# One more weight unit kept in bf16, the store issued first, and a new order of unit loads

### What is the reference?

```python
x = x + attn(layernorm(x))
x = x + moe(layernorm(x))
# attn(x)
i, f, g = x @ Wi.T, x @ Wf.T, x @ Wg.T
gate = sigmoid(f)
o = scan(o = gate * o_prev + silu(i) * (1 - gate))
out = g * rsqrt(mean(g * g) + eps) * g_norm_weight * (o * sigmoid(o))
return out @ Wo.T
# moe(x): d_ff 1024
vals, idx = top_k(x @ router_w.T, 2); w = softmax(vals)
expert_out[e] = (silu(x @ w1[e]) * (x @ w2[e])) @ w3[e]
return sum over the two chosen experts of w * expert_out
```

### Which lines change?

- Unit one of experts 1 to 7 is converted to bf16 in DRAM too: 28 conversions in place of 21. Four are issued in each of the groups three to six (three before), and three during token tiles 0, 3 and 6 of the output projection. The expert stage reads unit one from there.
- The next expert's units are loaded in the order four, two, three, one.
- The store of the block before is issued ahead of all unit loads of a block, no longer behind unit one.
- The wait for the conversions moves behind the first three gathers.
- At the start the first slot's i and f matmuls are cut in pieces of 128 columns and set between the first transposes; a sigmoid runs on ScalarE ahead of the first norm.
- Router of the last token tile: ScalarE evicts both halves, where VectorE took the second. The first block's transposes need the parity offsets, and ScalarE evicts them ahead of its wait for the tables; the scratch tables have another place.
- In a block the second set of hidden transposes stands behind the third of the four output groups, no longer behind the second.

```diff
@@ -87,6 +87,7 @@
     xn_d = nc.dram_tensor("xn2", [L + PADROWS, DM], BF16).ap()
     w3c_d = nc.dram_tensor("w3c", [(NEXP - 1) * 2 * 128, 8192], BF16).ap()
     w2c_d = nc.dram_tensor("w2c", [(NEXP - 1) * 128, 8192], BF16).ap()
+    w1c_d = nc.dram_tensor("w1c", [(NEXP - 1) * 128, 8192], BF16).ap()
 
     cf_d = nc.inline_tensor(const_f32(), name="cf")
     cb_d = nc.inline_tensor(const_b16(), name="cb")
@@ -206,7 +207,7 @@
         ixr = [[tab("ixr%d%d" % (u, par), 4 + u * 2 + par, I32) for par in range(2)] for u in range(4)]
         ixc = [tab("ixc%d" % h, 12 + h, I32) for h in range(2)]
         poff = tab("poff", 14, I32)
-        S0 = WR0 + 8 * KB
+        S0 = XT0 + 32 * KB
         ge3 = at("ge3", S0, NBLK * 8, F32)
         gx3 = at("gx3", S0 + 1280, NBLK * 8, F32)
 
...
@@ -340,10 +341,15 @@
                 if i < 14:
                     e.dma_start(out=w3c_d[i * 128:(i + 1) * 128, :],
                                 in_=w3_d[(i + 2) * 128:(i + 3) * 128, :]).then_inc(cv[i % 4], 16)
-                else:
+                elif i < 21:
                     x_ = i - 13
                     e.dma_start(out=w2c_d[(x_ - 1) * 128:x_ * 128, :],
                                 in_=w12_d[(2 * x_ + 1) * 128:(2 * x_ + 2) * 128, 8192:16384]
+                                ).then_inc(cv[i % 4], 16)
+                else:
+                    x_ = i - 20
+                    e.dma_start(out=w1c_d[(x_ - 1) * 128:x_ * 128, :],
+                                in_=w12_d[2 * x_ * 128:(2 * x_ + 1) * 128, 0:8192]
                                 ).then_inc(cv[i % 4], 16)
 
             e.dma_start(out=ws[0][:, 0:2048], in_=wp_d[0][:, 0:2048]).then_inc(w0_ld[0], 16)
@@ -368,7 +374,7 @@
             for g in range(1, len(GROUPS)):
                 for m in GROUPS[g]:
                     wload(m)
-                for _i in range(2 if g == 1 else 3):
+                for _i in range(2 if g == 1 else 3 if g == 2 else 4):
                     conv(nconv)
                     nconv += 1
             e.wait_ge(p_g, SLOT[(3, 13)] + 1)
@@ -391,6 +397,8 @@
                 e.wait_ge(v_ve2, t + 1)
                 e.tensor_tensor(out=rst2[:, t:t + 1], in0=ve2[:, t:t + 1], in1=cf[:, C_MH:C_MH + 1],
                                 op=ALU.pow).then_inc(g_rst2, 1)
+                if t in (0, 3, 6):
+                    conv(25 + t // 3)
                 if t == 1:
                     e.wait_ge(a_xn2, 1)
                     e.wait_ge(y_st[0], 16)
@@ -407,8 +415,6 @@
                 if t == 12:
                     e.wait_ge(p_o, 48)
                     e.dma_start(out=cw[0][:], in_=w3_d[0:128, :]).then_inc(e0_ld[4], 16)
-            for i in range(4):
-                e.wait_ge(cv[i], 16 * (6 if i < 1 else 5))
             for i in range(2):
                 e.wait_ge(n_st[i], 128)
             e.wait_ge(z_st, 32)
@@ -448,12 +454,13 @@
                 e.wait_ge(y_st[i], 80)
             e.wait_ge(p_xb, 2)
             gather(2)
+            for i in range(4):
+                e.wait_ge(cv[i], 16 * 7)
             for b in range(NBLK):
                 if b >= 1:
                     e.wait_ge(p_d, 4 * b)
                     wget(cw[1][:], w3c_d, ixc[1], b, q_w1[b % 2])
-                    if b == NBLK - 1:
-                        scatter(b - 1)
+                    scatter(b - 1)
                 if b < NBLK - 1:
                     for u in range(4):
                         if u % 2 == 0:
@@ -461,9 +468,7 @@
                         else:
                             e.wait_ge(p_up, 2 * b + 1 + u // 2)
                         for par in range(2):
-                            wget(unit[par][u], w12u_d if u < 3 else w2c_d, ixr[u][par], b, q_u[u][b % 2])
-                        if u == 0 and b >= 1:
-                            scatter(b - 1)
+                            wget(unit[par][u], (w1c_d, w12u_d, w12u_d, w2c_d)[u], ixr[u][par], b, q_u[u][b % 2])
                     e.wait_ge(p_h0, b + 1)
                     wget(cw[0][:], w3c_d, ixc[0], b + 1, q_w0[(b + 1) % 2])
                     if b + 3 < NBLK:
@@ -490,20 +495,40 @@
                                       in_=xn[t % 4][:, kk * 128:(kk + 1) * 128], identity=ident)
                 ins.then_inc(p_xt, 1)
 
+            def first(t):
+                e.wait_ge(a_xt, 2 * t + 2)
+                for p, done in enumerate((p_i, p_f)):
+                    if t == 0:
+                        e.wait_ge(w0_ld[p], 16)
+                    for k in range(16):
+                        ins = e.matmul(out=ps[p][:, t * 128:(t + 1) * 128],
+                                       lhsT=ws[0][:, p * 2048 + k * 128:p * 2048 + (k + 1) * 128],
+                                       rhs=xT[0][:, k * 512 + t * 128:k * 512 + (t + 1) * 128],
+                                       start=(k == 0), stop=(k == 15))
+                    if t == 3:
+                        ins.then_inc(done, 1)
+
             for t in range(4):
                 xtrans(t, 0)
                 xtrans(t, 1)
-            for n, (c, m) in enumerate(SLOTS):
+                if t >= 1:
+                    first(t - 1)
+            first(3)
+            e.wait_ge(w_ld[0], 16)
+            for k in range(16):
+                ins = e.matmul(out=ps[2][:], lhsT=ws[0][:, 4096 + k * 128:4096 + (k + 1) * 128],
+                               rhs=xT[0][:, k * 512:(k + 1) * 512], start=(k == 0), stop=(k == 15))
+            ins.then_inc(p_g, 1)
+            xtrans(4, 0)
+            xtrans(4, 1)
+            for n, (c, m) in list(enumerate(SLOTS))[1:]:
                 b = n % 2
                 w = ws[m % 4]
                 bi, bf, bg = ps[3 * b], ps[3 * b + 1], ps[3 * b + 2]
                 if m == 0:
                     e.wait_ge(a_xt, 8 * (c + 1))
                 if c == 0:
-                    if m == 0:
-                        e.wait_ge(w0_ld[0], 16)
-                    else:
-                        e.wait_ge(w_ld[m % 4], 16 * (m // 4 + 1))
+                    e.wait_ge(w_ld[m % 4], 16 * (m // 4 + 1))
                 if n >= 2:
                     e.wait_ge(v_x1, n - 1)
                 for k in range(16):
@@ -520,16 +545,12 @@
                                        lhsT=gsq[c - 1][:, q * 128:(q + 1) * 128], rhs=one1,
                                        start=True, stop=True)
                     ins.then_inc(p_ss, 1)
-                if n == 0:
-                    e.wait_ge(w0_ld[1], 16)
                 if n >= 2:
                     e.wait_ge(a_sf, n - 1)
                 for k in range(16):
                     ins = e.matmul(out=bf[:], lhsT=w[:, 2048 + k * 128:2048 + (k + 1) * 128],
                                    rhs=xT[c][:, k * 512:(k + 1) * 512], start=(k == 0), stop=(k == 15))
                 ins.then_inc(p_f, 1)
-                if n == 0:
-                    e.wait_ge(w_ld[0], 16)
                 if n >= 2:
                     e.wait_ge(v_u, n - 1)
                     e.wait_ge(a_sq, n - 1)
@@ -558,11 +579,7 @@
                     ins.then_inc(p_tr, 1)
 
             def router_L(t):
-                if t < NT - 1:
-                    e.wait_ge(a_tr, 2 * (t + 1))
-                else:
-                    e.wait_ge(a_tr, 2 * t + 1)
-                    e.wait_ge(v_tr, 1)
+                e.wait_ge(a_tr, 2 * (t + 1))
                 if t == 0:
                     e.wait_ge(rw_ld, 16)
                     e.wait_ge(v_ssv, 4)
@@ -651,7 +668,7 @@
 
             xtr(0, 0)
             xtr(0, 1)
-            e.wait_ge(v_tab, 1)
+            e.wait_ge(v_poff, 1)
             off = offset(0)
             GA, UP, HT = ps[0], ps[1], ps[7]
             DN = [ps[2], ps[3], ps[4], ps[6]]
@@ -717,7 +734,7 @@
                                        start=(k == 0), stop=False)
                     if dc == 3:
                         ins.then_inc(p_h0, 1)
-                    if dc == 1:
+                    if dc == 2:
                         e.wait_ge(v_h, 2 * b + 2)
                         for k in range(4):
                             ins = e.transpose(out=psb[7][:, (4 + k) * 128:(5 + k) * 128],
@@ -937,9 +954,6 @@
             e.tensor_scalar(out=xn2[1][:, 1024:2048], in0=xb[3][:, 1024:2048], scalar1=rst2[:, NT - 1:NT],
                             scalar2=nmr2[:, NT - 1:NT], op0=ALU.mult, op1=ALU.add).then_inc(v_xn2, 1)
             place(NT - 2)
-            e.wait_ge(p_lg, NT - 1)
-            e.wait_ge(p_tr, 2 * NT)
-            e.tensor_copy(out=xn2T[:, 1024:2048], in_=psb[4]).then_inc(v_tr, 1)
             top2(NT - 1)
             place(NT - 1)
 
@@ -1002,8 +1016,8 @@
             small(e.tensor_copy(out=parf[:], in_=ebj[:]))
             small(e.tensor_tensor(out=t1[:], in0=t1[:], in1=jb[:], op=ALU.add))
             e.wait_ge(v_st, nst)
-            small(e.tensor_scalar(out=poff[:], in0=parf[:], scalar1=-40960.0, scalar2=40960.0,
-                                  op0=ALU.mult, op1=ALU.add))
+            e.tensor_scalar(out=poff[:], in0=parf[:], scalar1=-40960.0, scalar2=40960.0,
```

(17 more changed lines are left out.)

### What does the profiler show before the change?

How to read it: one execution, slowest core, us unless ns; L and a number is a source line. 1 busy time by engine, 2 the same in 40 slices (tenths; PEclk the granted TensorE clock), 3 DMA queues, 4 the chain that set the end, 5 groups by cost and what they waited for, 6 DMA issues and landing times.

```text
span 1935.6 us, 26542 instructions; the slowest of 8 cores (1922.3 to 1935.6 us)
## 1 busy us (share of the span) xinstructions
PE 1824.1 (94%) x9644; PEld 867.8 (45%) x9644; DVE 705.2 (36%) x1586; ACT 506.6 (26%) x748; POOL 527.6 (27%) x548
## 2 busy tenths in 40 slices
PE   4999999999999999999949999989998999999996
PEld 2444444444444444444424444444444444444443
DVE  4565444444444444555552222212222222122221
ACT  5454222222222223444421112111211212122111
POOL 1000000000000000000015455545554545455551
PEclk9999999999999999999969999999999999999998
DMA  9896999999998558756646879998999999954333
GB/s 248 214 161 84 137 131 125 126 131 118 125 134 92 112 132 222 203 176 220 166 109 139 148 209 164 236 166 222 166 235 163 244 174 223 172 153 77 66 64 57
DMA packets 82311, 302.03 MB, mean 156 GB/s; under 512 B 52752, under 2 KB 53008, under 8 KB 60560
## 3 DMA queue, kind: packets, MB, share of 16 engines
q0 software_dynamic: 72256, 239.84, 71.6%
q1 hardware_dynamic: 9936, 60.51, 8.8%
HBM read 1509.70 MB, written 111.67 MB: 838 GB/s over the span
## 4 chain that ended last, share of the span: by engine, by line
PE 76%; DMA 10%; issue 4%; DVE 4%; POOL 3%; another core or an unknown queue 2%; ACT 1%; SPq 0%; POOLq 0%; DVEq 0%; ACTq 0%
PE ps L510 11%; PE ps L528 11%; PE ps L537 11%; PE ps L602 8%; DMA ww<-w,ixr 7%; PE ps L702 6%; PE ps L676 6%; PE ps L736 6%; PE ps L685 5%; PE ps L667 5%; PE ps L715 4%; DMA ws<-wp 2%; PE ps L645 1%; POOL ww L426 1%
## 5 line engine op out<-in xcount | busy, mean ns | idle before, releaser
L426 POOL DMA_INDIRECT ww<-w,ixr x228 | 227.4, 997 | 223.8 <-PE ps L667 95.1
L510 PE MATMUL ps<-xT,ws 128*128 128x512 bf16 x1024 | 235.9, 384 | 3.7 <-DMA ws<-wp 2.6
L537 PE MATMUL ps<-xT,ws 128*128 128x512 bf16 x1024 | 232.2, 380 | 0.0
L528 PE MATMUL ps<-xT,ws 128*128 128x512 bf16 x1024 | 232.2, 380 | 0.0
L602 PE MATMUL ps<-wo,U 128*128 128x512 bf16 x1024 | 228.3, 379 | 0.0
L676 PE MATMUL ps<-ww,xTb 128*128 x624 | 149.7, 396 | 23.5 <-DMA ww<-w,ixr 19.5
L1188 ACT ACTIVATE sg<-ps 128x512 f32<-128x512 f32 x78 | 46.6, 597 | 454.4 <-PE ps L685 177.3
L510 PEld LDWEIGHTS ps<-xT,ws 128*128 128x128 bf16 x1024 | 101.1, 99 | 128.3 <-issue 5.9
L537 PEld LDWEIGHTS ps<-xT,ws 128*128 128x128 bf16 x1024 | 100.4, 98 | 121.4 <-issue 2.5
L528 PEld LDWEIGHTS ps<-xT,ws 128*128 128x128 bf16 x1024 | 99.9, 98 | 117.8 <-issue 2.2
L602 PEld LDWEIGHTS ps<-wo,U 128*128 128x128 bf16 x1024 | 98.3, 98 | 113.6
(11 more groups left out here) (178 smaller groups left out, 1814.7 us busy)
## 6 DMA issues: line engine op xcount, KB each, us to landing
w3c<-w POOLq DMA_DIRECT2D x14, 2048.0 KB, 53.1
ws<-wp POOLq DMA_DIRECT2D x15, 1536.0 KB, 32.3
xs<-x SPq DMA_DIRECT2D x16, 1024.0 KB, 16.1
xb<-x SPq DMA_DIRECT2D x16, 1024.0 KB, 5.7
y<-xb SPq DMA_DIRECT2D x16, 1024.0 KB, 4.1
w2c<-w POOLq DMA_DIRECT2D x7, 2048.0 KB, 60.0
wo<-wo POOLq DMA_DIRECT2D x4, 2048.0 KB, 13.9
ww<-w POOLq DMA_DIRECT2D x4, 2048.0 KB, 17.4
```

The lines of the kernel that those rows point to most:

```text
L426: e.indirect_dma_start(out=dst, out_offset=None, in_=src, in_offset=bass.IndirectOffsetOnAxis(ap=ix[:, b:b + 1], axis=0), bounds_check=las ...
L510: ins = e.matmul(out=bi[:], lhsT=w[:, k * 128:(k + 1) * 128], rhs=xT[c][:, k * 512:(k + 1) * 512], start=(k == 0), stop=(k == 15))
L528: ins = e.matmul(out=bf[:], lhsT=w[:, 2048 + k * 128:2048 + (k + 1) * 128], rhs=xT[c][:, k * 512:(k + 1) * 512], start=(k == 0), stop=(k = ...
L537: ins = e.matmul(out=bg[:], lhsT=w[:, 4096 + k * 128:4096 + (k + 1) * 128], rhs=xT[c][:, k * 512:(k + 1) * 512], start=(k == 0), stop=(k = ...
```

### What were the times without the change?

| what | before |
|---|---|
| median time of 3 runs | 1935.64 us |
| time of the profiled execution | 1937.43 us |
| its span on the slowest core (core 3) | 1935.6 us |
| spans of the eight cores | 1922.3 to 1935.6 us |
| TensorE busy | 1824.1 us (94%) |
| TensorE busy, 0 to 30 us | 5.76 us |
| TensorE busy, 200 to 600 us | all of it |
| DMA share and rate, 200 to 300 us | 1.02, 132 GB/s |
| DMA share and rate, 640 to 700 us | 0.58, 100 GB/s |
| TensorE busy, 1060 to 1500 us | 414.33 of 440 us |
| TensorE before the second unit, put down to issue | 3.9 us, once |
| TensorE before the second set of hidden transposes, for DVE | 4.1 us, 9 times |
| TensorE before the second half of w3, for DVE | 3.1 us, 4 times |
| a weight tile of the attention, issue to landing (median) | 32.3 us |
| a conversion in DRAM, issue to landing (median) | 53.1 us (w3), 60.0 us (unit four) |

### Faster or slower?

Slower: a run takes 1.7% more time than it did.

The changed kernel takes 1967.94 us (median of 4 runs, 1962.93 to 1972.31). Its runs against those of the kernel before give a ratio of 1.0169, with a 95% interval of 1.012 to 1.0217: 1.7% slower, where the interval leaves open whether the loss reaches 2%. In some executions of any of these kernels the cores of a die get a lower clock and take some per cent longer (2053.18 and 1980.16 us of the kernel before), and the ratios leave these out. The profiled execution took 1965.1 us; its slowest core (core 0) has a span of 1963.3 us, 27.7 us more than the 1935.6 us before.

The account below looks back on a forecast made before the run. TensorE was taken as the expert stage's limit, held up by weight loads. Gains summed to about 36 us, less 3 us for cores gaining less: 33 us off 1935.6 us, so 1902 us, range 1884 to 1930 us.

Parts of the forecast that it names:

- Weight tiles land 32 us after issue in a group that lasts 83 us, so there should be slack.: DMA queue: seven more DRAM conversions should fit, despite a DMA share of 1.02 at 132 GB/s between 200 and 300 us.
- The strongest way to the other side: Groups with a fourth conversion: if each of four ran 17 us late, the time would be 1971 us; slower had chance 0.05.
- The chance of 0.05: Whole kernel: the chance given to slower, beside 0.35 for faster by over 2% and 0.60 for within 2%.
- The expert stage: 23 us of waits and 7 us of slow matmuls gained: Expert stage: TensorE's 19.5, 4.5 and 3.9 us of waits shrink to some 5 us; about 7 us of low-clock matmuls go too.
- 18.6 us of room: Expert stage: a block's 22.1 us less one unit's 3.45 us, against about 18 us expected per f32 load.
- leaves the queue sooner: Expert stage loads: unit one, now read in bf16, clears the queue earlier; no size of its own was given.
- The turn: about 4 us.: Change to the expert stage: first transposes no longer wait for the tables, gaining about 4 us of 4.68 us.
- The start: 2.6 us.: Kernel start: TensorE gets ahead, but its wait for the third tile's weights caps the gain at about 2.6 us.

### Why was the prediction wrong?

The prediction was 1902 us with a range of 1884 to 1930 us; measured were 1967.94 us, 1.7% slower, not 1.7% faster. The main cause is the seven added conversions, each f32 to bf16 within DRAM. With these left out and unit one read in f32 again, all else as changed, the time from the last attention slot to the first expert matmul was 283.0 us; with them it is 349.4 us. These 66.4 us are more than the 45.5 us that reading unit one in bf16 then saves in the expert stage (916.6 us to 871.1 us). The other edits by themselves gained nothing: without the conversions the kernel took 1943.29 us, 1.0008 times the kernel before.

Point by point:

- **"Weight tiles land 32 us after issue in a group that lasts 83 us, so there should be slack."** This is the step that failed. The slack was sought at the attention's weight tiles, and there it did exist: no matmul of the attention waited for one after the first 80 us. The next load with a deadline in that queue is the output projection's weight. Its four parts had landed 14 us after issue because the queue had run empty (a DMA share of 0.08 from 620 to 635 us). The figures for the sum were at hand. A group of two weight tiles (1.57 MB each) and three conversions (2.1 MB each) is 9.4 MB, or 75 us at the 126 GB/s of the kernel before from 551 to 620 us, within the group's 83 us. With a fourth it is 11.5 MB, or 92 us. The queue falls behind in every such group, and when the first part of that weight was issued, four conversions were still ahead of it. The four parts then landed 63 to 83 us after issue, and TensorE waited 37.2 us for them. With the four more conversions of the attention alone, the stretch was 50.8 us longer.
- **The three conversions in the projection had no term in the sum.** That is a part of the same step: their cost was covered by the same sentence on slack. With these three alone the stretch was 32.0 us longer. They hold back stores and loads of token tiles in another queue (one store of 512 KB took 38.4 us, where the median before was 6.5 us; its packets, of 0.17 us each, were spread among 16 KB packets of 1.8 us in GpSimd's queue, that of the conversions), and ScalarE, which needs that store's buffer again, holds back the eviction that TensorE waits for.
- **The strongest way to the other side** was named as the slack being used up, with 1971 us. The measured time is close to it by luck: the mechanism was put in the attention's groups (17 us in each of four), and none of these ran late. The chance of 0.05 was too small for a path of which one figure, a DMA share of 1.02, already said that the DMA engines were busy without a break in these groups.
- **The expert stage: 23 us of waits and 7 us of slow matmuls gained, through the order of the loads and the early store.** The size was right by luck, for the reason was not. The stage became 32.7 us shorter. But with all the edits of that stage and unit one still in f32 it took 916.6 us, 12.8 us more than the 903.8 us before. The waits before units two and three fell from 24.0 us to 13.8 us (on the profiled core of each), and a new one of 26.7 us came up before unit one, behind the store now issued right ahead of it. About 18 us had been put down for an f32 load, against 18.6 us of room; TensorE went on with unit one 19.2 to 20.5 us after its loads were issued. Only bf16, half the bytes to read for that unit, took this wait away. That unit one "leaves the queue sooner" stood in the prediction as a side remark, and it was worth more than the whole gain, 45.5 us.
- **The turn: about 4 us.** With the conversions left out, the time from the last slot to the first expert matmul was 283.0 us against 287.8 us. The size agrees, though this stretch holds the projection too and the turn was not measured alone.
- **The start: 2.6 us.** The cap by the weights was rightly seen, but the gain did not come: the last slot ended at 719.2 us against 720.5 us, and at 720.7 us in the same kernel without the added conversions. TensorE is done sooner with the first tile and then waits 11.4 us, in three waits, for weights for which it had waited 2.6 us before.

Two things stay open. That the early store is what makes unit one late is argued from its place in the queue, as no run put the store back alone. And whether some placing of the 28 conversions pays was not settled: the two tried, four at the attention's end or behind the weights of the projection, both lose.

### What carries over to other kernels?

Here, work in the background of a stage that TensorE bounds was free only while the DMA queue still drained before the next load with a deadline. Add up bytes over measured GB/s per period, and look for the load that follows the period, not only for those within it. A store's landing is part of the path when a buffer is reused after it, so a big transfer can stall an engine that never touches its data. When a stage gets faster after several edits at once, leave out one before crediting the others: here the edits without the bf16 unit made it 12.8 us longer.

### What did the runs show of the hardware?

A conversion of 2 MB (f32 read, bf16 written, all eight cores at once) took the queue about 18 us, by the spacing of their issues, each of which waited for a landing (19.1, 18.5 and 17.7 us). With the weight tiles between them the DMA shares were 0.99 to 1.02 at only 121 to 134 GB/s. A load of the same size from f32 into SBUF, a part of wo in the kernel before, landed in 13.9 us. So a DMA share near 1 with a rate far below the 248 GB/s seen in the changed kernel's first 30 us is no sign of room.

A big transfer in one queue stretches out a small one in another, in step with its packets. 128 packets of 4 KB in SyncE's queue went out in 2.8 us when GpSimd's queue was empty, and took 15.8 us while it sent packets of 16 KB. With no conversion in the projection the first store of a normed tile landed after 7.2 us (the four more of the attention kept), and after 38.1 us with the projection's three alone.

In the stretch from 720 to 770 us, in which TensorE had 12.81 us of work in 50 us, the granted clock was 0.56 on average: from 723.7 to 768.1 us it was 0.50, the lower level (1.2 GHz), and before and after that 1.00 (2.4 GHz). The 16 matmuls after a wait of 17.23 us took 4.97 us and not 3.62 us. A wait thus cost more than its length, here by 1.35 us. The page "TensorE: Matmul & The Clock Gate" of the Trainium skill, in "Part 1: The HAM clock gate", describes a clock that is full or half depending on how busy the engine has been. The trace agrees with these two levels.
